# A transformer layer behind a state-space stage on one core: the first stage without loops, its coefficients on GpSimd, its phases in PSUM

### Which function is being tuned?

```python
dt = exp(log_dt)                                  # (128,)
A = -exp(inv_A_real) + 1j * A_imag                # (128, 64)
dtA = A * dt[:, None]
Cc = Bc[None] * Cc * (exp(dtA) - 1.0) / A         # Cc from x: (16, 128, 64, 2)
V = exp(dtA[:, :, None] * arange(1024))
h = 2.0 * einsum('chn,hnl->chl', Cc, V).real      # (16, 128, 1024)
h = h + attention(layernorm(h))
h = h + ffn(layernorm(h))
```

### What was edited?

The loops over pairs of units become 16 units written out, and the semaphores count units. The coefficients' chain moves from VectorE to GpSimd, which computes the series for sine and cosine together in one 128x256 tile. The phases are computed in two halves of the channels, in PSUM; absolute values are taken by an AND of the sign bit. The exponentials of the magnitudes come straight from ScalarE in 32 activations, one for each step, and not from a product on GpSimd and one large activation. VectorE multiplies both tables, the second half of them after the first unit's factors have been issued. The product of a unit is split in two halves of one PSUM bank each, with the transposes of the unit before between them, and `v_second` lies in PSUM. The search for the scale and the exchange move into the 16 units, and the two parts of the first value weights are made while the last units drain. New helpers are `phases`, `tables` and `rotations` (the last does the old six operations on one half, in three parts).

```diff
+STEPS_OF = [P * k for k in range(TI)] + [TJ * k for k in range(TI)] + list(range(TJ))
+HALF_H = H // 2
...
+        with ExitStack() as tables_only:
+            phase_ps = [tables_only.enter_context(nc.psum_tensor(f"phase_ps{k}", [P, HALF_H, TAB], F32)) for k in two]
+        ps = [st.enter_context(nc.psum_tensor(f"ssm_ps{s}", [P, UH // 2, P], F32)) for s in two]
+        v_second = st.enter_context(nc.psum_tensor("v_second", [P, UH * P], F32))
         pt = st.enter_context(nc.psum_tensor("n_pt", [P, KT, P], F32))
...
-            with sp.Fori(0, VIS) as n:
-                for s in two:
-                    sp.wait_ge(s_tok[s], n + 2)
-                    sp.dma_start(h0_dram[:, channels(n, s), :], tok[s][:]).then_inc(s_out[s], 16)
-            first.exchange(sp, 0)
+            for u in range(UNITS):
+                sp.wait_ge(s_tok, u + 1)
+                sp.dma_start(h0_dram[:, channels(u), :], tok[u % 2][:]).then_inc(s_out[u % 2], 16)
+                if u == UNITS - 9:
+                    first.exchange(sp, 0)
...
+            for k in range(1, 7):
+                chain.mark(nc.gpsimd.memset(taylor[:, k - 1, 0:1], (-1) ** k / math.factorial(2 * k + 1)))
+                chain.mark(nc.gpsimd.memset(taylor[:, k - 1, 1:2], (-1) ** k / math.factorial(2 * k)))
+            pool.wait_ge(s_in, 16)
+            pool.wait_ge(s_im, 1)
+            y, y2, sin, cos = t[6], t[8], series[:, 0, :], series[:, 1, :]
...
+            chain.after(ts(y2[:], t[3][:], MAGIC, None, ALU.add))
+            chain.after(ts(y2[:], y2[:], MAGIC, None, ALU.subtract))
+            chain.after(tt(y[:], t[3][:], y2[:], ALU.subtract))
+            chain.after(ts(y[:], y[:], math.pi, None, ALU.mult))
+            chain.after(tt(y2[:], y[:], y[:], ALU.mult))
+            chain.after(tt(series[:], bc(y2[:], 2, 1), bc(taylor[:, 5, :], H, 2), ALU.mult))
+            for k in range(4, -1, -1):
+                chain.after(tt(series[:], series[:], bc(taylor[:, k, :], H, 2), ALU.add))
+                chain.after(tt(series[:], series[:], bc(y2[:], 2, 1), ALU.mult))
+            chain.after(ts(series[:], series[:], 1.0, None, ALU.add))
+            chain.after(tt(sin, sin, y[:], ALU.mult))
+            chain.mark(tt(y[:], sin, cos, ALU.mult))
+            chain.after(tt(t[7][:], sin, sin, ALU.mult))
+            pool.wait_ge(s_expm, 2)
+            chain.mark(ts(y[:], y[:], 2.0, None, ALU.mult))
+            chain.mark(ts(t[7][:], t[7][:], -2.0, None, ALU.mult))
+            chain.after(ts(t[8][:], t[4][:], 1.0, None, ALU.add))
...
+            a, b = t[7], t[8]
+            pool.wait_ge(s_square, 1)
+            chain.after(ts(t[10][N:P, :], t[6][N:P, :], -1.0, None, ALU.mult))
+            for dst, rows, of in ((a, slice(0, N), t[6]), (a, slice(N, P), t[9]), (b, slice(0, N), t[9]), (b, slice(N, P), t[10])):
+                tt(dst[rows, :], of[rows, :], inverse_square[rows, :], ALU.mult).then_inc(s_ab, 1)
...
+            for k in range(UNITS + 2):
+                if each(0, k):
+                    product(k, 0)
+                if each(1, k):
+                    to_tokens(k - 1)
+                if each(0, k):
+                    product(k, 1)
+                if each(2, k):
+                    to_features(k - 2)
...
+            for k, step in enumerate(STEPS_OF):
+                last = nc.scalar.activation(mag[:, :, k], t[2][:], ACT.Exp, scale=float(step))
+            last.then_inc(s_mag, 1)
...
+            for k in two:
+                hs = heads(k)
+                act.wait_ge(s_phase, k + 1)
...
+            for k in range(UNITS + 3):
+                if each(3, k):
+                    high(k - 3)
+                if each(2, k):
+                    normalise(k - 2)
+                if each(0, k):
+                    columns(k, 0)
+                if each(1, k):
+                    tokens(k - 1)
+                if each(0, k):
+                    columns(k, 1)
+                if each(1, k):
+                    deviation(k - 1)
+                if k == UNITS - 1:
+                    act.wait_ge(s_v, UNITS)
+                    for part in two:
+                        first.high(nc, act, 0, part)
...
+            def phases(k):
+                hs, turn = heads(k), phase_ps[k]
+                chain.after(tt(turn[:], bc(t[3][:, hs], TAB, 2), bc(steps[:], HALF_H, 1), ALU.mult))
+                chain.after(ts(tab1[:, hs, :], turn[:], MAGIC, MAGIC, ALU.add, ALU.subtract))
+                chain.after(tt(turn[:], turn[:], tab1[:, hs, :], ALU.subtract))
+                chain.mark(ts(tab1[:, hs, pair].bitcast(I32), turn[:, :, pair].bitcast(I32), 0x7FFFFFFF, None, ALU.bitwise_and))
+                chain.mark(ts(tab1[0:N, hs, j0].bitcast(I32), turn[0:N, :, j0].bitcast(I32), 0x7FFFFFFF, None, ALU.bitwise_and))
+                ts(tab2[N:P, hs, j0].bitcast(I32), turn[N:P, :, j0].bitcast(I32), 0x7FFFFFFF, None, ALU.bitwise_and).then_inc(s_phase, 1)
...
+            phases(0)
+            chain.mark(tt(inverse_square[:], t[1][:], t[1][:], ALU.mult))
+            chain.after(tt(nrm0[:, 0:H], aim, aim, ALU.mult))
+            chain.after(tt(inverse_square[:], inverse_square[:], nrm0[:, 0:H], ALU.add))
+            chain.after(nc.vector.reciprocal(inverse_square[:], inverse_square[:]))
+            ts(inverse_square[:], inverse_square[:], 2.0, None, ALU.mult).then_inc(s_square, 1)
+            phases(1)
...
+            def tables(k):
+                hs = heads(k)
+                dve.wait_ge(s_trig, k + 1)
+                chain.mark(tt(tab1[:, hs, :], tab1[:, hs, :], mag[:, hs, :], ALU.mult))
+                tt(tab2[:, hs, :], tab2[:, hs, :], mag[:, hs, :], ALU.mult).then_inc(s_tab, 1)
...
+            dve.wait_ge(s_mag, 1)
+            tables(0)
+            dve.wait_ge(s_tab, 1)
+            for part in range(3):
+                rotations(0, part)
+            first.find_tops(nc, dve, chain)
...
+            def second_power(u):
+                ch = channels(u)
+                if u:
+                    dve.wait_ge(s_v, u)
+                chain.after(tt(four(v_second[:], TJ), bc(tab2[:, ch, TI:2 * TI], TJ, 3), bc(tab2[:, ch, 2 * TI:TAB], TI, 2), ALU.mult))
+            def power(u):
+                dve.wait_ge(s_v1, u + 1)
+                tt(v[u % 2], v[u % 2], v_second[:], ALU.add).then_inc(s_v, 1)
...
+            for k in range(-1, UNITS + 3):
+                if each(-1, k):
+                    second_factor(k + 1)
+                if each(2, k):
+                    inverse(k - 2)
+                if each(-1, k):
+                    second_power(k + 1)
+                    power(k + 1)
+                if each(3, k):
+                    low(k - 3)
+                if k == 0:
+                    tables(1)
+                    dve.wait_ge(s_tab, 2)
+                if 1 <= k < 4:
+                    rotations(1, k - 1)
+                if k == UNITS - 10:
                     first.find_big(nc, dve, chain, 0)
-                if n == 1:
+                if k == UNITS - 5:
                     first.find_scale(nc, dve, chain, 0)
-            run(dve, [(4, inverse), (0, factors), (3, moments), (5, low)], chain, 2 * 4, weights)
-            first.low(nc, dve, 0, 0)
-            first.low(nc, dve, 0, 1)
+                if each(1, k):
+                    mean(k - 1)
+                if k == UNITS - 1:
+                    for part in two:
+                        first.low(nc, dve, 0, part)
     return sems
...
```

More of the change, by code:

```diff
@@ L147, in four, with channels, heads, each @@
             return room.rearrange("p (h a b) -> p h a b", h=UH, b=n)
[L149 to L172, removed]
+        def channels(u, start=0, end=UH):
+            return slice(u * UH + start, u * UH + end)
+        def heads(k):
+            return slice(k * HALF_H, (k + 1) * HALF_H)
+        def each(lag, k):
+            return 0 <= k - lag < UNITS
         @block.sync
@@ L203, in _ @@
[L203 to L279, removed]
-            def normalise(n, s):
-                apart(act, s_passed, (s_rs[s], n + 1), (s_trn[s], n + 1))
-                nc.scalar.activation(nrm[s], tok[s][:], ACT.Identity, scale=rs[s][:, 0:1], bias=rs[s][:, 1:2]).then_inc(s_nrm[s], 1)
-            def high(n, s):
-                apart(act, s_passed, (s_trn[s], n + 2))
-                nc.scalar.activation(xn_hi[:].rearrange("p k (c h) -> p k c h", h=H)[:, :, :, channels(n, s)],
-                                     pn[:].rearrange("p k (c h) -> p k c h", h=UH), ACT.Copy).then_inc(s_hi[s], 1)
-            run(act, [(2, columns), (4, deviation), (3, tokens), (4, normalise), (5, high)])
-            first.high(nc, act, 0, 0)
-            first.high(nc, act, 0, 1)
@@ new lines, in _ @@
+            chain = Chain(pool, s_pool)
+            tt, ts = nc.gpsimd.tensor_tensor, nc.gpsimd.tensor_scalar
+            for k in range(1, 7):
[4 more added lines that the diff above has]
+            y, y2, sin, cos = t[6], t[8], series[:, 0, :], series[:, 1, :]
@@ L351, in _ @@
```

(214 more changed lines are left out.)

102 lines of the change are left out of this document (11 added, 91 removed).

### What does the profiler show before the change?

The page is one execution under the profiler, slowest core; times in us unless marked ns, Lnnn a source line. Parts: engine busy times, 40 slices in busy tenths (PEclk is TensorE's granted clock), DMA queues, the critical chain, the costliest instruction groups (busy, mean ns, idle before and its releaser), DMA issues.

```text
span 2037.7 us, 31325 instructions
## 1 busy us (share of the span) xinstructions
PE 1884.0 (92%) x13212; PEld 1023.7 (50%) x13212; DVE 1163.9 (57%) x1476; ACT 615.4 (30%) x871; POOL 614.3 (30%) x261
## 2 busy tenths in 40 slices
PE   0377699999999999999999999999999999999999
PEld 0367566656666665545554444444444444444444
DVE  8999568777787878756644544444444445111011
ACT  2055333433433444421113333333333333200000
POOL 2676023433434333533112222223223222101101
PEclk9998699999999999999999999999999999999999
DMA  2022211111021222144433223223223222543341
GB/s 92 11 62 62 56 42 56 33 46 34 19 82 58 79 56 79 63 162 148 162 104 115 87 69 104 81 75 104 78 78 102 75 83 79 194 145 114 128 145 42
DMA packets 99812, 173.32 MB, mean 85 GB/s; under 512 B 13984, under 2 KB 75168, under 8 KB 91744
## 3 DMA queue, kind: packets, MB, share of 16 engines
q1 hardware_dynamic: 99680, 171.41, 26.2%
HBM read 114.22 MB, written 56.11 MB: 84 GB/s over the span
## 4 chain that ended last, share of the span: by engine, by line
PE 76%; DVE 7%; POOL 2%; issue 1%; ACT 1%; DMA 0%; ACTq 0%; DVEq 0%
PE acc L1140 15%; PE acc L1214 15%; PE acc L1141 15%; PE ps_p L944 3%; PE ps_p L946 3%; PE ps_p L945 3%; PE acc L1058 3%; PE acc L1060 2%; PE acc L1059 2%; PE ps_t L971 2%; PE ps_p L960 2%; PE ps_p L962 2%; PE ps_p L961 2%; PE ps_l L1156 2%; POOL prob L904 1%
## 5 line engine op out<-in xcount | busy, mean ns | idle before, releaser
L1140 PE MATMUL acc<-x_hi,q_f 128*128 128x512 f16 x1376 | 522.0, 379 | 0.0
L1141 PE MATMUL acc<-x_lo,q_f 128*128 128x512 f16 x1376 | 521.5, 379 | 0.0
L1214 PE MATMUL acc<-down_levels,hid_parts 128*128 128x512 f16 x1376 | 300.1, 379 | 0.0
L904 POOL TENSOR_TENSOR prob<-prob,mx 128x1024 f32<-128x1024 f32 x64 | 121.4, 1898 | 383.7 <-DVE mx L1497 383.7
L1140 PEld LDWEIGHTS acc<-x_hi,q_f 128*128 128x128 f16 x1376 | 134.6, 98 | 174.8 <-issue 17.8
L1214 PEld LDWEIGHTS acc<-down_levels,hid_parts 128*128 128x128 f16 x1376 | 133.2, 98 | 163.1 <-issue 5.0
L1141 PEld LDWEIGHTS acc<-x_lo,q_f 128*128 128x128 f16 x1376 | 134.7, 98 | 156.9
L915 POOL TENSOR_SCALAR q_f<-q_raw 128x2048 f16<-128x2048 int32 x22 | 118.0, 5366 | 314.1 <-PE acc L1141 312.5
L944 PE MATMUL ps_p<-x_hi,w_qk 128*128 128x512 f16 x512 | 194.7, 380 | 0.0
L945 PE MATMUL ps_p<-x_lo,w_qk 128*128 128x512 f16 x512 | 194.0, 379 | 0.0
L946 PE MATMUL ps_p<-x_hi,w_qk 128*128 128x512 f16 x512 | 194.0, 379 | 0.0
(11 more groups left out here) (285 smaller groups left out, 3072.5 us busy)
## 6 DMA issues: line engine op xcount, KB each, us to landing
q_raw<-in_gu_q SPq DMA_DIRECT2D x22, 1024.0 KB, 7.3
hidden_parts<-hidden SPq DMA_DIRECT2D x42, 512.0 KB, 3.5
hid_parts<-hidden_parts SPq DMA_DIRECT2D x15, 1376.0 KB, 6.5
down_raw<-in_down_q SPq DMA_DIRECT2D x22, 512.0 KB, 5.2
w_raw<-in_w_qk SPq DMA_DIRECT2D x8, 1024.0 KB, 4.9
h_tokens<-n_tok SPq DMA_DIRECT2D x16, 512.0 KB, 3.8
o_parts<-ot SPq DMA_DIRECT2D x32, 256.0 KB, 2.3
wv_raw<-in_w_o SPq DMA_DIRECT2D x8, 1024.0 KB, 5.1
```

What stands on the lines that cost most here:

```text
L904: nc.gpsimd.tensor_tensor(prob[s % 2][p][:], prob[s % 2][p][:], bc(mx[p][:], H, 2), ALU.subtract).then_inc(s_sub[p], 1)
L1140: nc.tensor.matmul(acc[u % 2][:, m, :], lev, x2_hi[:, k, tok], start=(k == 0), stop=False)
L1141: last = nc.tensor.matmul(acc[u % 2][:, m, :], lev, x2_lo[:, k, tok], start=False, stop=(k == KT - 1))
L1214: last = nc.tensor.matmul(acc[n % 2][:, b, :], parts[n % 3][:, at], levels[:, i, b * CH:(b + 1) * CH], start=(i == 0 and part == 0), stop= ...
```

### What were the times without the change?

| | us |
|---|---|
| median of 3 runs | 2041.17 (2038.68 to 2045.85) |
| the profiled execution | 2039.54 |
| its span in the profile | 2037.7 |
| TensorE busy in the span | 1884.0 (92%) |
| VectorE busy | 1163.9 (57%) |
| ScalarE busy | 615.4 (30%) |
| GpSimd busy | 614.3 (30%) |

### Did it help?

| | before | after |
|---|---|---|
| median, us | 2040.62 (4 runs) | 2007.01 (2006.5 to 2007.97, 4 runs) |
| span of the profiled execution, us | 2037.7 | 2005.3 |
| layer's first product starts, us | 236.63 | 204.19 |
| TensorE busy in the span | 1884.0 | 1877.7 |
| VectorE busy in the span | 1163.9 | 1137.4 |

What follows compares the result with a forecast made beforehand. VectorE was taken to bound the stretch before the layer's first product. 28 - 9 + 8 - 4 + 19 = 42 us gained puts the layer's start near 194.5 us and the time at 1999 us, range 1988 to 2013.

Steps and rivals of the forecast that it cites:

- the two stretches that it named: Start to the first unit's factor, 28 us gained, and last unit's sum to the layer, 19 us gained.
- the sum was 42 us: Whole first stage: 28 - 9 + 8 - 4 + 19 = 42 us gained before the layer's first product.
- three terms: In the units: returned tables and rotations cost some 9 us, less contention gains 8 us, the scale search costs about 4 us.
- VectorE bounds the tables, and the coefficients can run beside it: Tables: first unit's factor at about 47 us instead of 75.5, coefficients' chain on GpSimd done near 44 us; 28 us gained.
- Some 9 us of tables and rotations and 4 us of search return in the units, 8 us of contention go: Units: period falls from 7.9 to 7.4 us, 8 us gained, against 9 us returned work and 4 us search.
- a second power of 1.85 us: Units: a second power took 1.85 us where undisturbed, used to expect 7.4 us per unit and 8 us gained.
- The drain, without the search, is one unit's latency and the exit: Last units to the layer: 38.6 us falls to about 20 us without the search; 19 us gained.
- The strongest way to a slower kernel: GpSimd's roughly forty operations take over 80 us, TensorE bounds units at 8.5 us: about 2055 us; chance of slower 0.03.

### Why was the prediction right, and which terms were mis-sized?

The prediction said 1999 us, range 1988 to 2013; the kernel took 2007.0 us, 33.6 us less than before. The gain came from the two stretches that it named, and their sizes missed: the sum was 42 us and came to 32.4 us in the traces. The gains in the tables and in the drain were 7 and 6 us smaller than forecast, and the units lost 1.7 us in place of 5. Inside the units three terms missed and partly cancelled, which is luck.

The main cause of the gain: the first stage is a serial path, of VectorE's work up to the last unit and of waiting behind it, and the change shortens both ends. The first unit's factor comes 20.7 us earlier, because VectorE's work on the tables, busy 61.0 of 62.5 us up to that factor before, lost two operations held by GpSimd (11.3 and 8.9 us), the chain of coefficients and half of the tables. The drain is 13.4 us shorter, because the search for the scale, with 11.5 us of waiting for its trip through DRAM, no longer stands in it. The units between give 1.7 us back, and the other 1801.1 us stay as they were.

One part undone at a time, the layer started later than in the changed kernel by 11.2 us with the search at the end, 10.3 us with `v_second` in SBUF, 7.7 us with the phases in SBUF, and 5.5 us with the chain of coefficients on VectorE. These figures aren't independent: the phases in SBUF cost time only by holding the chain on GpSimd. The loop-free code by itself is not the cause: the kernel before with nothing but its loops written out took 0.9987 of its time (0.9971 to 1.0003).

1. *VectorE bounds the tables, and the coefficients can run beside it: 28 us.* Right in kind, 20.7 us measured. I had let the first unit's factor come at 47 us, 3 us behind the chain on GpSimd; it came at 54.8. The chain ended at 46.7 us, not 44: four of its operations were held 2.0 to 2.1 us each by VectorE's products of two SBUF tiles, and VectorE waited 4.9 us for it. The rotations behind it took 5.9 us, of which one operation 2.44 us where its like take 0.69 us. And three small operations for the bias limits, which I left out, took 2.1 us, of which one 128x16 operation 1.78 us. Phases and inverse square took 23.8 us (13.3 to 37.2), not 20, since a rounding of 2048 columns takes 2.29 us from PSUM and 1.23 us from SBUF, but this lay hidden: VectorE was done at 41.9 us and had to wait for the chain. With the chain on VectorE the first factor came at 61.1 us, so 14.4 of the 20.7 us come from the rest. Most of that, 8.3 us, is the chain without the operation that stood still for 8.9 us; 3.8 us are the phases, whose first product took 11.34 us before with a large product on GpSimd beside it and takes 2.3 us for each half.

2. *Some 9 us of tables and rotations and 4 us of search return in the units, 8 us of contention go: 5 us lost.* 1.7 us lost, and all three terms missed. The tables and rotations that return took 15.1 us in place of 9; one product took 4.0 us where the same in the first half took 2.5 us. The four operations most affected by contention give 17.1 us back (92.4 to 75.3), about twice what I took. I had read a second power of 1.85 us as undisturbed, but the shortest before took 1.21 us, and their mean went from 2.36 to 1.41 us. The sum reads one input from PSUM after and never takes longer than 1.22 us; before it took 1.58 us on average. The search cost 0.7 us in place of 4: its operations are 4.8 us of busy time, but without them the small operation that closes a unit's statistics was held 3.5 us more in all. The four operations less the returned ones and the search would leave a gain of 1.3 us; but one unit more of statistics and low parts, 3 us of VectorE's time, falls into this stretch after than before. My reading of the search's low cost, not tried further, is that added work partly fills the time in which VectorE would be held.

3. *The drain, without the search, is one unit's latency and the exit, about 20 us.* 25.2 us. The step is right: with the search put back behind the units the same stretch took 38.8 us, as before. The size missed 5 us. About 3 are the first value weights, which I had left out of this stretch: they stand ahead of unit 14's normalisation, and with them behind the last unit its low part started 2.8 us earlier, but they then cost 2.5 us at the end, so the order gains only 0.4. The other 2 us are what is left of the miss, presumably the unit's own steps taken too short; no run separates them.

4. *The strongest way to a slower kernel: GpSimd's dependent operations take over 80 us and TensorE bounds the units.* It didn't come. The chain took 33 us (13.5 to 46.7), and with its phases in SBUF, where it is held more, 41 us. From 80 to 180 us VectorE is busy 19.6 to 19.7 of every 20 us and TensorE 11.6 to 16.7, so VectorE still bounds the units.

Hold-ups of this kind are seen in every stretch in which both engines work. The timeline of the kernel before shows one of the largest: an operation of 128 columns, whose like take 0.29 us, starts with GpSimd's product and ends with it.

```profile
47.94 8.80 POOL L200 TENSOR_TENSOR w_v<-w_v,magnitude 128x4096 f32<-128x4096 f32 x1 [25.99 <-ACT w_v L263]
47.99 8.90 DVE L363 TENSOR_TENSOR ssm_t<-ssm_t,ssm_t 128x128 f32<-128x128 f32 x1
```

The Trainium skill, "SBUF — State Buffer", section "Who interferes with whom", says that a VectorE instruction with two SBUF inputs contends with a GpSimd one that reads SBUF, and that one with at most one SBUF input outside the two-port modes does not. The traces agree: the sum with one input in PSUM took 1.22 us in every unit where it took 1.66 us on average with both in SBUF, and GpSimd's small operations kept 0.4 to 0.7 us while VectorE read the phases from PSUM.

The Trainium skill, "VectorE: DVE Perf Modes", section "Why PSUM operands drop a tier", says that a PSUM operand caps fp32 at the plain rate. The rounding shows it: 2.29 us from PSUM, 1.23 us from SBUF.

### What carries over to other kernels?

Where VectorE and GpSimd work side by side, compare each operation's mean with its shortest: an excess is a sign that they hold each other up. Putting one input of VectorE's operation in PSUM removed it for that operation (10.3 us at the layer's start here). It can pay even where it makes operations slower: with the phases in SBUF VectorE was done with the first tables 2.7 us earlier and the layer started 7.7 us later. A chain moved to GpSimd ends when the last of its held operations does, so price it with the large VectorE operations that run beside it. A small search with a trip through DRAM belongs where the pipeline is full: in the drain it cost 11.2 us more. Writing loops out gained nothing clear of the noise here, where VectorE was 19.3 of 20 us busy in them.

### What I had not expected

Here the place of a tile counted by who reads it and not by who writes it: the product into `v_second` took 1.41 us to PSUM and 1.43 us to SBUF, while its reader went from 1.22 to 1.66 us. The same product had taken 2.36 us in the kernel before, in another order of VectorE's operations; that this is due to which operation meets GpSimd's was not tried. A search of 4.8 us of VectorE's time, put among the units, made them 0.7 us longer only.
